# Gated cross-attention with a feed-forward layer on one core: where the sums of squares of the weights, the rank-one corrections and the last feed-forward tiles stand in each engine's queue

## What was changed

In the first pass the squares of the key and value weights, and in step 0 those of the output weight, move on ScalarE from between the copies of the transposed probabilities (`p_transposed`) to behind `v_part`. The sums over the partitions and the exponents that follow from them move behind the first output tile of the step. For group 1 the output weight's squares, sum and exponent are cut off from the rest and come inside step 0; with them ScalarE's first two splits of the output weight in step 0 move behind `exp(0, 1)`. VectorE's low parts of the query weight are done in two pairs. The four rank-one corrections of the tiles 8 to 11 move from the last step and behind it to step 25. At the end tiles 12 to 15 are scaled out of PSUM ahead of their own corrections, and GpSimd adds the four biases ahead of its last two sums; the order of the stores follows.

```diff
             if s == 1:
-                return 3 if col == 0 else 4
-            return s + 3
+                return 3 if col == 0 else 4 if col < 3 else 5
+            return s + 4
...
                         store(t)
-            for t in LATE + FFN_DVE:
+            for t in LATE[:2] + FFN_DVE[:2] + LATE[2:] + FFN_DVE[2:]:
                 store(t)
...
                     split_wv(g + 2)
-            for pair in (0, 2):
-                for t in LATE[pair:pair + 2]:
-                    ffn_add(t)
-                for t in FFN_DVE[pair:pair + 2]:
-                    residual(t)
+            ffn_add(LATE[0])
+            ffn_add(LATE[1])
+            for t in FFN_DVE:
+                residual(t)
+            ffn_add(LATE[2])
+            ffn_add(LATE[3])
...
             squares_kv(1)
-            squares_d(1, 0)
-            squares_d(1, 1)
             v_part(0)
...
                         split_wq(1, h)
+                    squares_d(1, 0)
+                    squares_d(1, 1)
                     split_wk(1)
...
                 exp(n, 0)
-                if tb == 0:
+                if 0 < n < GROUPS:
                     split_wd(g, 0)
...
                 exp(n, 1)
+                if n == 0:
+                    split_wd(g, 0)
+                    split_wd(g, 1)
                 if tb == 0:
...
                 p_transposed(n, 0)
-                if prep:
-                    squares_kv(g + 2)
                 if ahead:
                     k_part(m)
-                if n == 0:
-                    squares_d(2, 0)
                 p_transposed(n, 1)
-                if n == 0:
-                    squares_d(2, 1)
                 av_part(n, 0)
...
                     v_part(m)
+                if prep:
+                    squares_kv(g + 2)
+                if n == 0:
+                    squares_d(2, 0)
+                    squares_d(2, 1)
                 if g in (5, 6) and tb + 1 < BLOCKS:
...
-            def step_factors(n):
-
-                dve.wait_ge(w_pow_ok, scale_count(n + 1, 3))
+            def score_factor(n):
+
+                dve.wait_ge(w_pow_ok, scale_count(n, 2))
                 dve.wait_ge(c_both_ok, 2)
...
                                   ALU.mult, ALU.mult).then_inc(f_ok, 1)
+                dve.wait_ge(f_ok, 2 * n + 1)
+
+            def step_factors(n):
+
+                if n > 0:
+                    score_factor(n)
+                dve.wait_ge(w_pow_ok, scale_count(n + 1, 3))
                 dve.tensor_scalar(f_y[:, n:n + 1], w_pow[:, n, 2:3], w_pow[:, n + 1, 3:4], c_both[:, 1, 0:1],
...
             v_part(0)
-            weight_scale(1, slice(1, 4))
+            weight_scale(1, slice(1, 3))
             dve.wait_ge(const_ok, 1 + HPG)
...
                 t0 = ffn * TILES if ffn is not None else 0
-                if tb == 0:
+                if 0 < n < GROUPS:
                     step_factors(n)
-                elif g == 0:
+                elif g == 0 and tb > 0:
                     block_factors(tb)
+                if n == 0:
+                    score_factor(n)
                 scores(n, 0)
...
                 q_part(m, 1)
+                if n == 0:
+                    weight_scale(1, slice(3, 4))
+                    step_factors(n)
                 if ffn is not None:
...
                 v_part(m)
-                if tb == 0 and g + 1 < GROUPS:
-                    weight_scale(g + 2, slice(0, 4) if g + 2 < GROUPS else slice(3, 4))
-                if g == 3 and tb + 1 < BLOCKS:
-                    ctx_scale(tb + 1)
-                    ctx_factors(tb + 1)
                 for j in range(TILES):
...
                         y_part(n, j)
+                    if j == 0 and tb == 0 and g + 1 < GROUPS:
+                        weight_scale(g + 2, slice(0, 4) if g + 2 < GROUPS else slice(3, 4))
+                    if j == 0 and g == 3 and tb + 1 < BLOCKS:
+                        ctx_scale(tb + 1)
+                        ctx_factors(tb + 1)
                     if g == GROUPS - 1:
...
                         ffn_zero(t0 + j)
+                    if g == 1 and tb == BLOCKS - 1:
+                        ffn_zero(LATE[j])
                     if prep:
-                        split_wq(g + 2, j)
+                        if j in (1, 2):
+                            split_wq(g + 2, 2 * j - 2)
+                            split_wq(g + 2, 2 * j - 1)
                     if g == norm_step(tb) - 2 and tb + 1 < BLOCKS and j in (1, 2):
...
             av_part(n, 1)
-            ffn_zero(LATE[0])
             ffn_scaled(LATE[1])
-            ffn_zero(LATE[1])
             y_part(n, 0)
...
             ffn_scaled(LATE[3])
-            ffn_zero(LATE[2])
-            ffn_zero(LATE[3])
             for pair in (0, 2):
                 for t in FFN_DVE[pair:pair + 2]:
+                    ffn_scaled(t)
+                for t in FFN_DVE[pair:pair + 2]:
                     ffn_zero(t)
-                for t in FFN_DVE[pair:pair + 2]:
-                    ffn_scaled(t)
                     ffn_result(t)
...
                     if n < GROUPS:
-                        pe.wait_ge(w_exp_ok, scale_count(n + 1, 3))
+                        pe.wait_ge(w_exp_ok, scale_count(n + 1, 3 if n > 0 else 2))
                     if n % GROUPS == 4 and n // GROUPS + 1 < BLOCKS:
...
                     pe.wait_ge(s_masked, 2 * n + 1)
+                    if n == 0:
+                        pe.wait_ge(w_exp_ok, scale_count(1, 3))
                 bank16 = pp[:, :].bitcast(F16)
...
             pe.wait_ge(w_exp_ok, 3)
-            weight_norms(1, 3, squares_done(1))
+            weight_norms(1, 2, squares_done(1) - 2)
...
                 q_unit(m, 1)
+                if n == 0:
+                    pe.wait_ge(s_masked, 1)
+                    weight_norms(3, 3, squares_done(1))
                 if ffn is not None:
...
                 v_unit(m, range(TILES // 2, TILES))
-                if tb == 0 and g + 1 < GROUPS:
-                    weight_norms(0 if g + 2 < GROUPS else 3, 3, squares_done(g + 2))
-                if g == 3 and tb + 1 < BLOCKS:
-                    ctx_norm(tb + 1, scale_count(g + 2, 0) if tb == 0 else scale_count(GROUPS, 3))
                 if n == LAST - 1:
...
                 y_unit(n, 0)
+                if tb == 0 and g + 1 < GROUPS:
+                    weight_norms(0 if g + 2 < GROUPS else 3, 3, squares_done(g + 2))
+                if g == 3 and tb + 1 < BLOCKS:
+                    ctx_norm(tb + 1, scale_count(g + 2, 0) if tb == 0 else scale_count(GROUPS, 3))
                 av_unit(n, 2)
```

## The program it belongs to

```python
# x, ctx: 32 x 64 x 512 (2048 tokens of 512), weights W* f32
Q = (layernorm(x) @ Wq.T)          # 32 heads of 128, 4 heads per key/value head
K = ctx @ Wk.T; V = ctx @ Wv.T     # 8 key/value heads of 128
scores = causal_mask(Q K^T * 128 ** -0.5)
attn = softmax(scores) V
x = x + tanh(g_xattn) * (attn @ Wd.T)
w = (unpack_6bit(qweight) - zero_point) * scale
x = x + tanh(g_ffn) * (layernorm(x) @ w.T + bias)
```

## Where the time went without the edit

| | |
|---|---|
| time, median of 3 executions | 1074.34 us (1073.34 to 1075.73) |
| profiled execution: its time / its span | 1073.39 us / 1071.6 us |
| busy in the span: TensorE, VectorE, ScalarE, GpSimd | 1027.7, 670.9, 474.8, 236.8 us |
| chain that ended last, by engine | TensorE 84%, VectorE 7%, ScalarE 6% |
| stretch 300 to 1000 us, TensorE busy | 99.08 to 99.84 us of each 100 |
| last stretch, 1000 to 1072 us, TensorE busy, granted clock | 59.42 us, 0.91 |

### Its profile

The page is one execution under the profiler, slowest core; times in us unless marked ns, Lnnn a source line. Parts: engine busy times, 40 slices in busy tenths (PEclk is TensorE's granted clock), DMA queues, the critical chain, the costliest instruction groups (busy, mean ns, idle before and its releaser), DMA issues.

```text
span 1071.6 us, 20150 instructions
## 1 busy us (share of the span) xinstructions
PE 1027.7 (96%) x8000; PEld 577.8 (54%) x8000; DVE 670.9 (63%) x1361; ACT 474.8 (44%) x937; POOL 236.8 (22%) x245
## 2 busy tenths in 40 slices
PE   5899999999999999999999999999999999999995
PEld 3455554555555555555555555555555555555542
DVE  6856666666578566655566566555557655555688
ACT  5767676576534243353334323254433423333322
POOL 1545465465504100010003110010000300000013
PEclk9999999999999999999999999999999999999997
DMA  7757644435245133233321443312323332223211
GB/s 274 238 163 250 217 175 160 158 129 177 98 150 197 50 129 118 104 114 118 119 84 55 177 158 119 118 53 86 119 106 112 119 118 89 65 106 131 72 35 59
DMA packets 64251, 137.08 MB, mean 128 GB/s; under 512 B 5409, under 2 KB 38177, under 8 KB 53537
## 3 DMA queue, kind: packets, MB, share of 16 engines
q1 hardware_dynamic: 64160, 135.81, 36.9%
HBM read 93.85 MB, written 25.17 MB: 111 GB/s over the span
## 4 chain that ended last, share of the span: by engine, by line
PE 84%; DVE 7%; ACT 6%; issue 2%; DMA 0%; SPq 0%; POOL 0%; DVEq 0%; ACTq 0%; POOLq 0%
PE pa L1210 39%; PE py L1210 30%; PE av L1321 5%; PE pp L1304 2%; PE ps L1290 2%; PE py L1382 2%; PE pp L1290 2%; PE av L1358 1%; ACT junk L567 1%; ACT q L628 1%; ACT junk L577 1%; DVE q L833 1%; ACT wd L623 1%; DVE sc L879 1%; DVE sc L890 1%
## 5 line engine op out<-in xcount | busy, mean ns | idle before, releaser
L1210 PE MATMUL pa<-xT,wq 128*128 128x512 f16 x1536 | 342.4, 379 | 6.4 <-DVE q L833 3.5
L1210 PE MATMUL py<-wd,att 128*128 128x512 f16 x1488 | 337.1, 379 | 0.0
L1210 PEld LDWEIGHTS pa<-xT,wq 128*128 128x128 f16 x1536 | 146.0, 98 | 186.6 <-issue 18.9
L1210 PEld LDWEIGHTS py<-wd,att 128*128 128x128 f16 x1488 | 143.8, 98 | 156.2
L628 ACT ACTIVATE q<-pa 128x512 f16<-128x512 f32 x128 | 75.8, 592 | 249.4 <-PE pa L1210 249.4
L912 DVE SCALAR_TENSOR_TENSOR xacc<-py,f_y,xacc 128x512 f32<-128x512 f32 x128 | 95.9, 749 | 137.0 <-PE py L1210 136.9
L674 ACT ACTIVATE att<-av 128x256 f16<-128x256 f32 x256 | 80.8, 385 | 152.2 <-PE av L1321 151.8
L903 DVE SCALAR_TENSOR_TENSOR att<-av,att 128x256 f16<-128x256 f32 x256 | 93.4, 417 | 66.0 <-ACT att L674 66.0
L833 DVE SCALAR_TENSOR_TENSOR q<-pa,q 128x512 f16<-128x512 f32 x128 | 87.8, 686 | 66.6 <-ACT q L628 63.8
L1210 PE MATMUL pa<-wv,cT 128*128 128x128 f16 x1536 | 96.2, 219 | 0.0
L1210 PEld LDWEIGHTS pa<-wv,cT 128*128 128x128 f16 x1536 | 89.8, 98 | 0.9
(11 more groups left out here) (127 smaller groups left out, 1095.2 us busy)
## 6 DMA issues: line engine op xcount, KB each, us to landing
wq<-kept_q SPq DMA_DIRECT2D x24, 1024.0 KB, 7.0
wd<-kept_d SPq DMA_DIRECT2D x23, 1024.0 KB, 4.8
v_dup<-v_nat SPq DMA_DIRECT2D x128, 128.0 KB, 2.4
raw_d<-in_wdT SPq DMA_DIRECT2D x8, 1024.0 KB, 8.8
kept_q<-wq SPq DMA_DIRECT2D x8, 1024.0 KB, 7.4
kept_d<-wd SPq DMA_DIRECT2D x8, 1024.0 KB, 4.9
raw_q<-in_wqT SPq DMA_DIRECT2D x7, 1024.0 KB, 5.7
wk<-kept_k SPq DMA_DIRECT2D x24, 256.0 KB, 7.2
```

What stands on the lines that cost most here:

```text
L1210: last = pe.matmul(out, stationary(a, i), moving(b, i), start=(i == 0 and (a, b) == PASSES[0]), stop=(i == count - 1 and (a, b) == PASSES[ ...
```

## Forecast, written ahead of the run

TensorE was taken to bound the kernel, busy 1027.7 of 1071.6 us. Steps 1 to 5 (3.7), step 0 (-0.3) and the tail (2.8) summed to 6.2 us, giving 1068.2 us, between 1065.3 and 1071.0.

## Timing with the edit

About level: a run takes 0.42% less time than it did.

| | before | after |
|---|---|---|
| time, median of 8 executions each | 1074.46 us (1072.87 to 1076.09) | 1069.89 us (1068.51 to 1071.71) |
| ratio after / before | | 0.9958, 95% interval 0.9946 to 0.9970 |
| span of the profiled execution | 1071.6 us | 1067.7 us |
| busy TensorE, VectorE, ScalarE, GpSimd | 1027.7, 670.9, 474.8, 236.8 us | 1026.9, 677.1, 476.4, 235.3 us |

The kernel became 4.6 us faster. The work of the engines is nearly the same (VectorE is busy 6.2 us longer, the others within 1.6 us). What changed is who waits.

What follows compares the result with a forecast made beforehand.

Steps and rivals of the forecast that it cites:

- the tail: Behind the last step: 2.8 us counted, as two corrections leave for step 25 (2.4 us) and two go behind the scaling.
- the gain of steps 1 to 5: First pass: TensorE's five waits for the copy of the transposed probabilities, 3.7 us together, go in full.
- Step 0: First pass: the 1.7 us wait for the probabilities' copy is not cashed; a loss of 0.3 us is booked.
- the wait of 1.5 us for the output weight's squares: Step 0: this wait goes, but VectorE is busy there with the query weight, so it counts 0.3 us.
- GpSimd's late split of the output weight: Step 0: its high parts come about 3 us later, so GpSimd ends near 62.9, the first output tile starting at 62.40.
- the forecast's bound of 4.7: Tail: with two corrections behind the scaling, TensorE starts the last two tiles up to 4.7 us earlier.
- The collision that the prediction feared: Tail: GpSimd's biases slow VectorE's last normalisation by the tail's gain; with step 0's 3 us, about 1074.0; within 0.2%: 0.05.
- VectorE the limit at the end: Tail: VectorE, doing all scalings, corrections and sums itself, becomes the limit; 2.8 us counted.

## Looking back

### Why the prediction was nearly right, and which terms were off

The prediction was 1068.2 us, 6.2 us faster, between 1065.3 and 1071.0 (6.2 us off the 1074.34 us measured by then is 1068.1; the 0.1 us changes nothing). The measured medians are 1069.89 and 1074.46 us, 4.6 us faster. The direction and the range held; the sum was 1.6 us too large, because one loss was overlooked, one was far too small, and the tail was counted too high, while the gain of steps 1 to 5 was counted 1 us too low. That this last error offset a part of the others was luck. The pair of traces, whose spans differ by 3.9 us, gives the account against the 6.2 us: 1.0 more in steps 1 to 5, 1.2 less around step 0, 1.1 less in step 6, 0.8 less in the tail, 0.2 less elsewhere.

**The main cause of the gain: squares out of the way of a copy.** ScalarE did two squares, of the key and value weights, between its two copies of the transposed probabilities, and TensorE waited at the second copy, 0.73 us in steps 1 to 5 and 1.7 us in step 0. Moving the squares behind `v_part` took the wait away in steps 1 to 5 at no new cost there, and left 0.6 us of it in step 0 when nothing else was changed. With this part alone the kernel took 1068.2 us against 1074.7 (ratio 0.9934, 0.9914 to 0.9955), where the whole first pass of the change took 1072.3 us (0.9971, 0.9958 to 0.9984). So the other parts of the first pass cost about 4.1 us by the medians, which is why the whole change gained no more than this one part. With it steps 1 to 5 went from 162.53 to 157.84 us. In all seven kernels with this part those steps took 157.83 to 157.86 us. Before, ScalarE in step 1:

```profile
88.09 0.99 ACT L667 COPY pT<-pp 128x1024 f16<-128x1024 f16 x1
...
88.98 0.63 ACT L577 ACTIVATE junk<-raw_k 128x512 bf16<-128x512 f32 x1
...
89.52 0.20 ACT L577 ACTIVATION_READ_ACCUMULATOR junk<-raw_k 128x1 f32 x1
...
89.74 0.63 ACT L577 ACTIVATE junk<-raw_v 128x512 bf16<-128x512 f32 x1
...
90.28 0.19 ACT L577 ACTIVATION_READ_ACCUMULATOR junk<-raw_v 128x1 f32 x1
90.37 0.58 ACT L634 ACTIVATE k<-pa 128x512 f16<-128x512 f32 x1
90.85 1.00 ACT L667 COPY pT<-pp 128x1024 f16<-128x1024 f16 x1
...
91.91 1.05 PE L1321 MATMUL av<-pT,v_dup 128*128 128x256 f16 x8 [0.73 <-ACT pT L667]
```

And after, where only the copy of k stands between the two copies and TensorE doesn't wait:

```profile
89.59 1.00 ACT L668 COPY pT<-pp 128x1024 f16<-128x1024 f16 x1
...
90.69 0.60 ACT L635 ACTIVATE k<-pa 128x512 f16<-128x512 f32 x1
...
91.38 1.01 ACT L668 COPY pT<-pp 128x1024 f16<-128x1024 f16 x1
...
92.52 1.04 PE L1338 MATMUL av<-pT,v_dup 128*128 128x256 f16 x8
```

The prediction counted 3.7 us for the five steps, from the waits. They gave 4.67: 0.83 instead of 0.73 in four of them, and 1.36 in step 3, where TensorE's wait for the exponent ahead of the context's sum also fell, from 1.2 to 0.7 us.

**Step 0: booked as a loss of 0.3 us, it lost 1.9 (33.12 to 35.03 us).** A step is counted here from its mark, the start of its second score product, to the next one's. In two other kernels with the same order of the squares and splits it took 34.6, a loss of 1.5; the first pair had 0.4 us more of waiting for q. Of either, about 0.4 us is work that only crossed the mark, which came 0.41 us earlier. That is what became of the wait of 1.5 us for the output weight's squares, for which the prediction gave 0.3 us: the next product waited 2.16 us for VectorE's exponent instead of 0.70, and what was gained is the 0.41 us by which the mark came earlier. The size was about right.

The prediction had named one debt, GpSimd's late split of the output weight, which was to end near 62.9 us; it ended at 62.22 and cost 0.76 us of waiting. The step of the reasoning that failed is that this was taken for the only one. Four splits of the output weight instead of two now stand in front of ScalarE's copy of q's third head. TensorE waited 0.85 us for q there instead of 0.28, and 0.5 us at the first copy of the probabilities. Before and after:

```profile
50.12 1.32 ACT L623 ACTIVATE wd<-raw_d,w_mul 128x512 f16<-128x512 f32 x2
...
51.35 0.57 ACT L628 ACTIVATE q<-pa 128x512 f16<-128x512 f32 x1
```

```profile
50.23 2.56 ACT L624 ACTIVATE wd<-raw_d,w_mul 128x512 f16<-128x512 f32 x4
...
52.70 0.57 ACT L629 ACTIVATE q<-pa 128x512 f16<-128x512 f32 x1
```

And the squares of the output weight for group 2, moved behind `v_part` along with the others, ended after the first output tile and held the partition sum for 0.96 us. With these last squares put back alone, step 0 took 33.35 us instead of 34.6, so they are the largest single part of the loss. With the output weight's squares for group 1 and its splits put back to their old places instead, the waits of 0.85 us for q, for the copy and for GpSimd were gone (0.33 us for q was left at an earlier product), and the wait for the squares grew from 0.96 to 1.87 us. That execution had a granted clock of 0.77 in the step, and a step with the same code took 36.00 us at such a clock against 34.6. Taking off that 1.4 us gives an estimate of 1.0 us for what this cut costs in the step, against the 0.4 us by which it moves the mark; no trace at full clock shows it.

**Step 6: put at nothing in the prediction, a loss of 1.06 us.** The prediction passed over the pairing of the query weight's low parts on VectorE. Two of them behind the third output tile, instead of one each behind the third and the fourth, push the layernorm's statistics and so the next step's scores back at the start of step 6, where TensorE waits for q's low part. With the pairing alone undone the step took 34.08 us instead of 35.66. The other steps have no statistics there and lose nothing by the pairs.

**Tail: counted at 2.8 us, it gave 0.9 to 2.0.** The mechanism was as forecast: TensorE began the last two tiles 4.9 us earlier by the clock of the trace, 2.95 us of it counted from the mark of step 31 (42.38 us behind it instead of 45.33), where the prediction had up to 4.7, and its wait fell from 5.9 to 1.2 us. In the first pair of traces the tail shrank by 1.98 us. Over four kernels with the changed tail it took 51.0 to 52.3 us, mean 51.8, and over three with the old one 52.3 to 53.0, mean 52.7, so the first pair was a favourable one; between the means lie 0.9 us. The kernel with the changed first pass and the old tail took 1072.3 us, against 1069.9 with both; the ratios 0.9971 and 0.9958 have intervals that overlap.

Two things ate the rest. First, the biases moved ahead on GpSimd slowed VectorE's low parts from 1.31 to 3.02 us for two. With GpSimd's biases put back behind its sums, TensorE began 4.67 us earlier than in the kernel before, counted from the same mark, which is the forecast's bound of 4.7. The biases then slowed the next sum and correction on VectorE, which was no earlier at the end of tile 13 (46.57 against 46.33 us behind the mark). The collision that the prediction feared is real. Its place matters for TensorE, which was done in time with the biases back and late without.

Second, the forecast made VectorE the limit at the end. In the changed order it wasn't: in all four traces with it TensorE's last sixteen products took 5.06 to 6.33 us at mean granted clocks of 0.71 to 0.56, and VectorE waited 0.61 us for them at 5.06 and 1.47 to 1.89 us at the others. Only with the biases back did VectorE not wait, and the tail was the shortest of all, 50.54 us (the times, 1069.5 and 1069.9 us, don't tell the two orders apart). There the products took 3.61 us at full clock, but with 6.33 us they would still have ended at 46.99, just ahead of VectorE's last scaling at about 47.1 (an estimate from these rows). One trace of that order is all there is.

The Trainium skill, "GPSIMD Engine Reference", section Specifications, says that GpSimd shares its interfaces to SBUF with VectorE, with contention for VectorE instructions that have two inputs in SBUF. The trace of the changed kernel agrees: the low part (two inputs in SBUF) went from 1.31 to 3.02 us for two beside GpSimd, while the scaling out of PSUM took 1.27 us for two, with GpSimd's sum beside it and without.

### What to carry to other kernels

Look in front of the copy that the bounding engine waits for: work of the same engine with a later deadline that stands there is the cheapest gain, and its worth can be read from the wait. When such work is moved, check each moved instruction against its own next reader; of four moves in this first pass one paid 4.7 us in steps 1 to 5, two cost 1.3 and 1.6 us, and the fourth gained 0.4 us ahead of step 0 and gave back more inside it by an estimate. A wait that vanishes from the list may only have changed its name: look at the next wait of the same engine before booking the gain. Compare the kernels stage by stage between fixed marks: the times of the changed kernels with one part undone couldn't be told apart, while steps 1 to 5 repeated to 0.03 us over seven traces. Stages with a varying clock, step 0 and the tail, don't repeat like that: read the granted clock beside them. Test each part alone on the kernel before as well as undone in the changed one: that is where the largest difference in time stood, 1068.2 against 1072.3 us.

### What the hardware showed unexpectedly

The granted clock fell in the same stretch of step 0 in three of eight executions (0.76, 0.77 and 0.78 between 38 and 45 us, else 1.00), though TensorE had waited about the same 2.2 us just ahead of it in all of them (one wait of 2.15 to 2.16 us, or 1.47 and 0.70). It cost an estimated 1.4 us, from 36.00 against 34.6 us for step 0 with the same code. At the end, the last sixteen products of 512 columns took 3.61 us in one execution at a granted clock of 1.00, and 6.33 in another at a mean of 0.56, after waits of 1.23 us in both; the waits before that were 1.58 us in the first, and 2.22 and 1.07 us in the second. What makes the clock fall in one and not in the other stays open. In the changed kernel the granted clock was 0.50 from 1057.00 to 1059.56 us, the lower of the two levels (1.2 GHz), and there the weight loads come 0.43 us apart:

```profile
1057.00 0.15 PEld L1399 LDWEIGHTS py<-ff_w,xT 128*128 128x128 f16 x1 [0.28 <-issue]
1057.43 0.15 PEld L1399 LDWEIGHTS py<-ff_w,xT 128*128 128x128 f16 x1 [0.28 <-issue]
```

The Trainium skill, "TensorE: Matmul & The Clock Gate", section "Wait — 56ns, not 53.3ns?", gives 426.7 ns from start to start at 1.2 GHz and 215.7 ns at 2.4 GHz for 512 columns. The trace agrees with the first (0.43 us) and nearly with the second (3.61 us for sixteen, 0.226 each).

A square with its sum is two instructions on ScalarE, the activation (0.63 us for 512 elements a partition) and a read of the accumulator (0.19 to 0.20 us). Two such pairs, from 88.98 to 90.37 us, hold the engine for 1.39 us.
